# Attention and feed-forward kernel: the second query block is prepared before the first scores, and the loads are reordered

**Profile.** How to read it: one execution, slowest core, us unless ns; L and a number is a source line. 1 busy time by engine, 2 the same in 40 slices (tenths; PEclk the granted TensorE clock), 3 DMA queues, 4 the chain that set the end, 5 groups by cost and what they waited for, 6 DMA issues and landing times.

```text
span 236.1 us, 6715 instructions; the slowest of 8 cores (233.7 to 236.1 us)
## 1 busy us (share of the span) xinstructions
PE 221.6 (94%) x2568; PEld 165.4 (70%) x2568; DVE 149.4 (63%) x463; ACT 155.5 (66%) x428; POOL 90.9 (38%) x143
## 2 busy tenths in 40 slices
PE   5959898899979989999999999999999999999995
PEld 5915355556658878886578888866788886588863
DVE  2397878888776748858997867488848304800004
ACT  3394887677688858996689879885887641143410
POOL 6421689579458449973323122222231210000000
PEclk9976999999999999999999999999999999999999
DMA  6595688945743655446013300000110000110002
GB/s 133 133 242 144 163 196 192 219 127 145 184 122 136 202 160 135 133 111 159 0 47 99 83 4 3 0 3 0 49 44 4 3 0 0 47 44 3 0 0 89
DMA packets 12335, 21.01 MB, mean 89 GB/s; under 512 B 2256, under 2 KB 2512, under 8 KB 12304
## 3 DMA queue, kind: packets, MB, share of 16 engines
q1 hardware_dynamic: 12304, 20.60, 33.0%
HBM read 13.38 MB, written 2.10 MB: 66 GB/s over the span
## 4 chain that ended last, share of the span: by engine, by line
PE 72%; DVE 9%; POOL 6%; DMA 5%; issue 2%; SPq 2%; ACT 2%; POOLq 0%; DVEq 0%
PE f_bank L918 33%; PE f_bank L937 10%; PE t_bank L1021 6%; PE o_bank L965 6%; PE s_bank L1063 5%; DMA y<-in_L_ffn_w 5%; PE f_bank L989 4%; DVE masked L771 3%; PE m_bank L897 2%; POOL w_lo L514 2%; PE m_bank L873 2%; POOL w_q L507 1%; POOL probs_t L488 1%; DVE stats L814 1%; PE f_bank L946 1%
## 5 line engine op out<-in xcount | busy, mean ns | idle before, releaser
L771 DVE CUSTOM_DVE_ANT_0 masked<-s_bank,mask 128x256 f32<-128x256 f32 (+1 forms) x128 | 61.4, 485 | 17.9 <-PE s_bank L1063 15.9
L598 ACT ACTIVATE probs_t<-t_bank 128x256 f32<-128x256 f32 (+1 forms) x128 | 54.6, 436 | 9.9 <-PE t_bank L1021 9.0
L488 POOL TENSOR_SCALAR_AFFINE_SELECT probs_t<-probs_t 128x512 f32<-128x512 f32 x48 | 31.7, 675 | 65.8 <-ACT probs_t L598 65.8
L568 ACT ACTIVATE hq<-f_bank,b_sb 128x256 fp8e4<-128x256 f32 x64 | 30.4, 475 | 34.9 <-PE f_bank L918 34.7
L616 ACT ACTIVATE masked<-masked,nbias 128x256 f32<-128x256 f32 (+1 forms) x80 | 44.4, 555 | 0.8 <-DVE nbias L771 0.7
L1063 PE MATMUL s_bank<-keys,queries 96*128 96x256 f16 (+1 forms) x128 | 39.3, 308 | 5.1 <-DVE nmax L771 2.4
L1021 PE MATMUL t_bank<-queries,keys 128*128 128x128 f16 x320 | 39.4, 221 | 0.7 <-ACT queries L602 0.4
L918 PE MATMUL f_bank<-xt_hi,w_hi 128*128 128x256 f16 x256 | 38.4, 272 | 0.1
L918 PE MATMUL f_bank<-xt_lo,w_hi 128*128 128x256 f16 x256 | 38.4, 272 | 0.0
L918 PE MATMUL f_bank<-xt_hi,w_lo 128*128 128x256 f16 x256 | 38.4, 272 | 0.0
L1021 PEld LDWEIGHTS t_bank<-queries,keys 128*128 128x128 f16 x320 | 23.8, 98 | 14.7 <-issue 6.1
(11 more groups left out here) (111 smaller groups left out, 291.6 us busy)
## 6 DMA issues: line engine op xcount, KB each, us to landing
w_raw<-in_L_ffn_w SPq DMA_DIRECT2D x16, 256.0 KB, 4.3
y<-in_L_ffn_w SPq DMA_DIRECT2D x16, 256.0 KB, 3.5
x<-in_x SPq DMA_DIRECT2D x8, 256.0 KB, 5.1
ctx_sb<-in_ctx SPq DMA_DIRECT2D x8, 256.0 KB, 4.7
queries<-packed_q SPq DMA_DIRECT2D x14, 128.0 KB, 2.7
out_y<-y SPq DMA_DIRECT2D x7, 256.0 KB, 2.0
keys<-packed_k SPq DMA_DIRECT2D x12, 128.0 KB, 3.2
queries<-packed_q SPq DMA_DIRECT2D x14, 64.0 KB, 3.0
```

Of the source, the lines that this page charges most:

```text
L488: nc.gpsimd.affine_select(out=corner, in_=corner, compare_op=ALU.is_ge, fill=0.0, base=0, pattern=[[0, GRP], [-1 if before else 1, P]], ch ...
L568: nc.scalar.activation(hq[:, f, s % 2, :], f_bank[(f + 1) % 2][:, 0:HALF * P], ACT.Relu, bias=b1_sb[:, f:f + 1], saturate=False).then_inc( ...
L598: nc.scalar.activation(probs_t[:, u % PROBS, h % GRP, 0:width * P], tile[:, 0:width * P], ACT.Exp, scale=SCALE).then_inc(expt_done, 1)
L771: nc.vector.tensor_tensor_reduce(masked[:, m % 3, 0:width * P], tile[:, 0:width * P], mask[:, col:col + width * P], scale, BIG, ALU.add, A ...
```

**Old kernel.**

| quantity | before |
|---|---|
| time, median of 3 runs | 237.89 us (237.89 to 241.58) |
| the profiled execution's own time | 237.85 us |
| its span on the slowest core (eight cores: 233.7 to 236.1) | 236.1 us |
| TensorE matmuls busy | 221.6 us (94%) |
| ScalarE busy | 155.5 us (66%) |
| VectorE busy | 149.4 us (63%) |
| GpSimd busy | 90.9 us (38%) |
| mean granted TensorE clock of the eight cores | 0.983 to 1.0 |

**Reference program.**

```python
# x, ctx: (16, 512, 512), 16 heads of 32; mask: 1 where |i - j| <= 128
q = layernorm(x)                                   # per row, eps 1e-5
w = einsum('bhnd,bhmd->bhnm', heads(q), heads(ctx)) / sqrt(32)
w = w * mask - 1e9 * (1 - mask)
x = x + tanh(g_xattn) * merge(softmax(w) @ heads(ctx))
h = relu(layernorm(x) @ w1.T + b1)                 # 512 -> 2048
hq, wq, bq = fp8(h), fp8(w2), fp16(b2)             # float_quantize
x = x + tanh(g_ffn) * fp16(hq @ wq.T + bq)         # 2048 -> 512
```

**Patch.** The warm-up has 19 matmuls instead of 24. The statistics, the norm and the float16 split of query block 1 are issued ahead of slot 0, among the work on query block 0 and key block 1; its transpose moves from slot 7 (`QT_AT + 16 + 11`) to slot 1, and that of key block 2 from slot 8 to slot 6. The first loads are issued in another order (x of block 1 ahead of context block 1, and without the wait for context block 1), some later ones move to slots 5 and 9, and the four first pieces of w1 are issued in slots 0, 4, 5 and 9. The small loads have semaphores of their own. The arithmetic stays.

```diff
--- before.py
+++ after.py
@@ -69,16 +69,18 @@
 STATS1_AT, NORM1_AT, Q_HI_AT, Q_LO_AT = QT_AT - 7, QT_AT - 5, QT_AT - 4, QT_AT - 2
 KT_AT = -24
 K_HI_AT, K_LO_AT = KT_AT - 6, KT_AT - 5
-Q_LATER = {1: 11, 2: 8}
+Q_LATER, K_LATER = {1: 5, 2: 8}, {2: -2}
 
 FFN_AT = HEADS * (HALF - 1) + XT_AT + 2
 FFN1_RATE, FFN2_RATE = 8, 4
 
-WARM_UP = 24
+WARM_UP = 19
 FILLED = range(4, 16)
 LAST_SPLIT = 352
 SPREAD = 9
 W1_AT, W1_STEP = 12, 4
+W1_FIRST = (0, 4, 5, 9)
+AFTER_QUERIES, AFTER_KEYS = 5, 9
 W2_AT, W2_STEP = FFN_AT - 4, 2
 BULK_AT, BULK_STEP = 16, 8
 
@@ -91,7 +93,7 @@
 
 def key_due(t, at, blocks):
 
-    return [n for n in range(K_DIRECT, blocks) if t == at + HEADS * n]
+    return [n for n in range(K_DIRECT, blocks) if t == at + HEADS * n + K_LATER.get(n, 0)]
 
 
 def query_due(t, at, blocks):
@@ -228,7 +230,8 @@
         m_bank = bank("m_bank")
 
 
-        consts_ready, small_in = sem("consts_ready"), sem("small_in")
+        consts_ready, gates_in = sem("consts_ready"), sem("gates_in")
+        b1_in, b2_in = sem("b1_in"), sem("b2_in")
         ones_ready, nmax_ready = sem("ones_ready"), sem("nmax_ready")
         picks_landed = [sem(f"picks_landed{i}") for i in range(BLK)]
         gates_ready, b2_ready = sem("gates_ready"), sem("b2_ready")
@@ -372,26 +375,35 @@
 
         @block.sync
         def _(sp):
-            sp.dma_start(x1_of(0), x_rows[0]).then_inc(x_landed[0], 16)
-            sp.dma_start(ctx_of(0), ctx_rows[0]).then_inc(ctx_landed[0], 16)
-            for n in range(1, BLK):
+            def load_x(n):
+                sp.dma_start(x1_of(n), x_rows[n]).then_inc(x_landed[n], 16)
+
+            def load_ctx(n):
                 sp.dma_start(ctx_of(n), ctx_rows[n]).then_inc(ctx_landed[n], 16)
-                if n == 1:
-                    sp.wait_ge(ctx_landed[n], 16)
-                sp.dma_start(x1_of(n), x_rows[n]).then_inc(x_landed[n], 16)
-                if n == 1:
-                    for kb in range(2):
-                        sp.dma_start(keys[ROWS:P, kb, :, :], picks).then_inc(picks_landed[kb], 16)
-                elif n == 2:
-                    for kb in range(2, BLK):
-                        sp.dma_start(keys[ROWS:P, kb, :, :], picks).then_inc(picks_landed[kb], 16)
-
-            for i, gate in enumerate((g_xattn, g_ffn)):
-                sp.dma_start(gates[:, i:i + 1], gate.rearrange("(a n) -> a n", a=1).broadcast_to([P, 1])).then_inc(small_in, 16)
-            sp.dma_start(b1_sb[:], b1t).then_inc(small_in, 16)
-            sp.dma_start(norm2[:, 1, :], b2.rearrange("(a n) -> a n", a=1).broadcast_to([P, D])).then_inc(small_in, 16)
+
+            def load_picks(kb):
+                sp.dma_start(keys[ROWS:P, kb, :, :], picks).then_inc(picks_landed[kb], 16)
+
+            load_x(0)
+            load_ctx(0)
+            load_x(1)
+            load_ctx(1)
+            load_ctx(2)
+            load_picks(0)
+            load_picks(1)
+            load_x(2)
+            load_ctx(3)
+            load_picks(2)
 
             for t in CLOCK:
+                if t == AFTER_QUERIES:
+                    load_picks(3)
+                    for i, gate in enumerate((g_xattn, g_ffn)):
+                        sp.dma_start(gates[:, i:i + 1], gate.rearrange("(a n) -> a n", a=1).broadcast_to([P, 1])).then_inc(gates_in, 16)
+                    sp.dma_start(norm2[:, 1, :], b2.rearrange("(a n) -> a n", a=1).broadcast_to([P, D])).then_inc(b2_in, 16)
+                if t == AFTER_KEYS:
+                    load_x(3)
+                    sp.dma_start(b1_sb[:], b1t).then_inc(b1_in, 16)
 
                 for n in key_due(t, KT_AT + 2, BLOCKS):
                     if n >= K_DIRECT:
@@ -421,7 +433,7 @@
                         sp.dma_start(x1_of(n), x_rows[n]).then_inc(x_landed[n], 16)
 
                 for f in range(FT):
-                    if t == max(0, W1_AT + W1_STEP * (f - W1_STAGES) + 2):
+                    if t == (W1_FIRST[f] if f < W1_STAGES else W1_AT + W1_STEP * (f - W1_STAGES) + 2):
                         if f >= W1_STAGES:
                             sp.wait_ge(w1_lo_done, 2 * (f - W1_STAGES + 1))
                         sp.dma_start(w1_stage(f), w1t[f]).then_inc(w1_landed[f % W1_STAGES], 16)
@@ -472,7 +484,12 @@
             pool.wait_ge(veps1_done, 1)
             nc.gpsimd.tensor_tensor(rstd1[:, 0:1], veps1[:, 0:1], mhalf[:], ALU.pow).then_inc(rstd1_done, 1)
             k_lo(0)
+            pool.wait_ge(veps1_done, 2)
+            nc.gpsimd.tensor_tensor(rstd1[:, 1:2], veps1[:, 1:2], mhalf[:], ALU.pow).then_inc(rstd1_done, 1)
             k_lo(1)
+            pool.wait_ge(q_hi_done, 2)
+            nc.gpsimd.tensor_tensor(q_split[:, 1, :, 1, :], by_head(norm1[:]), q_split[:, 1, :, 0, :],
+                                    ALU.subtract).then_inc(q_lo_done, 1)
             for t in CLOCK:
 
                 for n in key_due(t, K_LO_AT, BLOCKS):
@@ -542,6 +559,8 @@
                 hs = heads_of(pairs)
                 nc.scalar.activation(q_split[:, 0, hs, 0, :], by_head(norm1[:])[:, hs], ACT.Copy).then_inc(done, 1)
             k_hi(1)
+            act.wait_ge(norm1_done, 2)
+            nc.scalar.activation(q_split[:, 1, :, 0, :], by_head(norm1[:]), ACT.Copy).then_inc(q_hi_done, 1)
             q_odd_copy(FIRST, qT_first, q_odd_first)
             k_odd_copy(0, FIRST, kT_first, k_odd_first)
             k_odd_copy(1, FIRST, kT_first, k_odd_first)
@@ -565,10 +584,12 @@
                     for f in range(FT):
                         if t == ffn1_done_at(s, f) + 1:
                             act.wait_ge(ffn1_done, s * FT + f + 1)
+                            if s == 0 and f == 0:
+                                act.wait_ge(b1_in, 16)
                             nc.scalar.activation(hq[:, f, s % 2, :], f_bank[(f + 1) % 2][:, 0:HALF * P], ACT.Relu,
                                                  bias=b1_sb[:, f:f + 1], saturate=False).then_inc(hq_done, 1)
-                if t == 12:
-                    act.wait_ge(small_in, 64)
+                if t == 20:
+                    act.wait_ge(gates_in, 32)
                     nc.scalar.activation(tg[:], gates[:], ACT.Tanh).then_inc(gates_ready, 1)
 
                 for n, g, u in unit(t, ONES_LAG + 1, BLOCKS):
@@ -655,21 +676,33 @@
                 dve.wait_ge(odd, n + 1)
                 nc.vector.tensor_copy(both(keys[2 * DH:3 * DH, n], pairs), both(keys[DH:2 * DH, n], pairs)).then_inc(done, by)
 
-            dve.wait_ge(x_landed[0], 16)
-            nc.vector.bn_stats(stats1[:, 0, :], x1_of(0)).then_inc(stats1_done, 1)
-            dve.wait_ge(stats1_done, 1)
-            nc.vector.bn_aggr(aggr1[:, 0, :], stats1[:, 0, :]).then_inc(aggr1_done, 1)
-            dve.wait_ge(aggr1_done, 1)
-            nc.vector.tensor_scalar(veps1[:, 0:1], aggr1[:, 0, 1:2], EPS, None, ALU.add).then_inc(veps1_done, 1)
-            dve.wait_ge(rstd1_done, 1)
-            nc.vector.tensor_scalar(norm1[:], x1_of(0), aggr1[:, 0, 0:1],
-                                    rstd1[:, 0:1], ALU.subtract, ALU.mult).then_inc(norm1_done, 1)
+            def early_stats(n):
+
+                dve.wait_ge(x_landed[n], 16)
+                nc.vector.bn_stats(stats1[:, n, :], x1_of(n)).then_inc(stats1_done, 1)
+                dve.wait_ge(stats1_done, n + 1)
+                nc.vector.bn_aggr(aggr1[:, n, :], stats1[:, n, :]).then_inc(aggr1_done, 1)
+                dve.wait_ge(aggr1_done, n + 1)
+                nc.vector.tensor_scalar(veps1[:, n:n + 1], aggr1[:, n, 1:2], EPS, None, ALU.add).then_inc(veps1_done, 1)
+
+            def early_norm(n):
+
+                dve.wait_ge(rstd1_done, n + 1)
+                if n > 0:
+                    dve.wait_ge(q_lo_done, n)
+                nc.vector.tensor_scalar(norm1[:], x1_of(n), aggr1[:, n, 0:1],
+                                        rstd1[:, n:n + 1], ALU.subtract, ALU.mult).then_inc(norm1_done, 1)
+
+            early_stats(0)
+            early_norm(0)
+            early_stats(1)
             dve.wait_ge(norm1_done, 1)
             for pairs, ready, done in ((FIRST, q_hi_first, q_lo_first), (SECOND, q_hi_done, q_lo_done)):
                 hs = heads_of(pairs)
                 dve.wait_ge(ready, 1)
                 nc.vector.tensor_tensor(q_split[:, 0, hs, 1, :], by_head(norm1[:])[:, hs], q_split[:, 0, hs, 0, :],
                                         ALU.subtract).then_inc(done, 1)
+            early_norm(1)
             q_even_copy(FIRST, qT_first, q_even_first)
             k_even_copy(0, FIRST, kT_first, k_even_first)
             q_third_rows(FIRST, q_even_first, q_odd_first, q_rows_first, 1)
@@ -695,8 +728,8 @@
                         ).then_inc(q_packed, 1)
                 if t == 0:
                     dve.wait_ge(consts_ready, 8)
-                if t == 14:
-                    dve.wait_ge(small_in, 64)
+                if t == 19:
+                    dve.wait_ge(b2_in, 16)
                     nc.vector.tensor_copy(b2_q[:], norm2[:, 1, :]).then_inc(b2_ready, 1)
 
```

**Effect.** Run time went up by 2.4%.

The changed kernel took 245.09 us in the median, the kernel before 238.11 us in the same series (four runs of each). The ratio is 1.0238, with a 95% interval from 1.018 to 1.0295: slower by about 2.4%.

The account below looks back on a forecast made before the run. A serial start-up chain was taken to set the time up to the first scores, with VectorE freeing the score banks in the first slots. 1.0 + 1.6 - 0.3 = 2.3 us gained gave 235.6 us, range 232.9 to 237.8 us.

Parts of the forecast that it names:

- a gain of 2.3 us: Whole kernel: 1.0 us at the start plus 1.6 us in the first slots, less 0.3 us of weight waits.
- The transposes begin 1.7 us earlier and the first scores 1.0 us earlier: Start-up: five fewer warm-up matmuls free PE at about 9.0 us; first scores at 12.7 us instead of 13.69.
- where I had put it at 10.0: Start-up: ScalarE's first copy was forecast to start at about 10.0 us instead of 10.99.
- About 2.1 us of VectorE's work leaves the first slots, 1.6 us is gained: First slots: block 1's statistics and norm, about 2.1 us, leave VectorE there; 1.6 us counted as gained.
- the term of 1.6 us: First slots: the gain counted from about 2.1 us of VectorE work on block 1 leaving them.
- The 0.5 us that I had taken off for the copy of the transposed queries: First slots: deducted from the 2.1 us because a moved copy of the transposed queries now falls in slot 2.
- I had expected that stretch to stay as long: After the first slots: PE's stretch at granted clock 0.53 would come earlier but last about as long.
- The rest follows the slots, and waits for the weight transfers take back 0.3 us: Rest of kernel: unchanged work follows the slots, most of the lead reaches the end, weight waits may cost 0.3 us.
- The term of 0.3 us: Rest of kernel: loss allowed for waits for the weight transfers.
- The way to the other side: Start: longer PE pause, earlier clock fall, low level some 3 us longer, first loads contending; kernel ends at 238.9 us.

**Why the prediction was wrong.**

The main cause of the measured outcome, 245.09 us instead of 238.11: the changed order puts six loads (a piece of w1, a quarter of the constant key rows, the two gates, b2, another piece of w1) into the one queue between the transfers of query block 1 and those of key block 2. They carry 896 KB and two bursts of 4-byte packets. On the slowest core the keys are ready at 19.6 us, are issued from 23.2 us and land at about 31 us. TensorE, which waited 0 to 1.6 us for them before (0.6 on the mean of the cores), waits 4.0 to 6.9 us, 5.6 on the mean. After that idle time it runs at its 1.2 GHz level to between 34 and 38 us. With these loads issued in slot 0 instead, and nothing else altered, the kernel took 236.40 us, ratio 0.990 (0.9866 to 0.9935), against 1.024 for the change as made.

The steps of the prediction (235.6 us, a gain of 2.3 us):

1. *The transposes begin 1.7 us earlier and the first scores 1.0 us earlier.* The first half held: the warm-up ends at 8.94 us and the transposes begin at once. The second failed. The mean start of the first scores went from 12.93 to 13.74 us. On the slowest core they went from 13.69 to 13.89 us. There VectorE waited 0.99 us for block 1's x, whose statistics began at 7.43 us, and they stand on VectorE ahead of block 0's low parts, which slid from 7.15 to 8.46 us. Then came block 1's norm, and ScalarE's split of it ended at 10.89 us, so ScalarE's first copy of queries started at 10.91 us instead of 10.99, where I had put it at 10.0. PE was given 1.7 us that the next engines could not use.

2. *About 2.1 us of VectorE's work leaves the first slots, 1.6 us is gained.* The mechanism was right and its size too small. From slot 0 to slot 15 the kernel before takes 13.94 us, the changed one 10.65: 3.3 us. Nearly all of it comes without the clock: two cores of each kernel had the full clock in all of these slots, and there they take 13.0 us before and 10.0 us after. So the term of 1.6 us measured 3.0. The 0.5 us that I had taken off for the copy of the transposed queries was no loss, as this copy lies in these slots in both kernels (at 21.00 us before, at 16.23 us after, on the slowest cores); and the copy of b2 (0.42 us), moved from slot 14 to slot 19, left them too. On the cores with a low stretch the low clock takes another 0.4 to 1.9 us before and 0.6 to 1.8 us after. On the slowest core TensorE was back at 2.4 GHz by 18 us, where the kernel before still had a granted clock of 0.53 from 18 to 22 us; I had expected that stretch to stay as long. No run has the shorter warm-up alone or the moved work alone.

3. *The rest follows the slots, and waits for the weight transfers take back 0.3 us.* This is the step that failed and turned the sign. The term of 0.3 us was for weights alone, and up to 60 us no core of the changed kernel waits for a weight; the wait that came, 5.6 us for the keys of block 2, has no term in the sum. I never read the queue of the sync engine in its new order. The rest does follow the slots: from slot 24 to slot 48 both kernels take 28.15 us. So a lag is carried to the end just as a lead is, and the lead of 2.5 us at slot 15 became a lag of 2.6 us at slot 16 and of 4.2 us at slot 24, with the low clock between them: these eight slots take 8.5 us, and 7.1 us with the same loads in slot 0, where no core waits over 0.3 us for the keys.

4. *The way to the other side: a longer pause before the first scores, a low clock of some 3 us more, contending first loads.* Its first half came about. TensorE pauses 2.0 to 2.7 us before the first scores instead of 1.6, and from 13 to 18 us six of the eight cores have a granted clock of 0.63 to 0.73, where the kernel before has 0.70 on one and 0.91 or more on the others. But it did not last: from 18 to 22 us seven cores have 0.91 or more, where the kernel before has 0.50 to 0.66 on six. The low clock that bore on the outcome came after the idle of slot 16, as its consequence, and not for the shorter warm-up: the run with the loads in slot 0 has the same 19 matmuls and is faster than the kernel before.

With the loads placed in slot 0 the sum comes out at -0.7 us for the start, 3.2 us gained by slot 15, another 0.6 us at slot 16 (the kernel before has its small wait there), and 0.8 us lost on the way to the last scores: 2.4 us in all, by -2.37 us at slot 127 and 1.0% of the time. My 2.3 us agrees with that only in the total, which is luck: the start had the wrong sign and the slots gave twice the term.

Neither the gates nor the other loads are the cause alone. With the gates alone moved behind the keys the wait fell from 5.6 to 3.7 us and the time to 242.1 us; with b2 and the key rows moved instead, to 3.1 us and 242.4 us. And with the gates, b2 and the key rows behind the keys and the two pieces of w1 in slot 0, the wait was only handed on: ScalarE and VectorE then waited 2.5 to 8.4 us for the gates and b2, at 243.6 us. With those two readers moved later, VectorE waited for the transfers of block 2's queries, at 241.8 us. What stays open is the last 0.8 us of the lag, between slots 48 and 127: on four cores of the changed kernel the granted clock between 60 and 110 us is 0.95 to 0.98, but two cores of the kernel before and four of the run with the loads in slot 0 have 0.97 there too. That run loses 0.6 us over the same slots, so most of this loss comes without the wait too, and no run isolates why.

**What to carry to other kernels.**

A queue is a schedule of its own: when loads are reordered, write down what stands ahead of each transfer that someone waits for, when it is ready, issued and landed, and who reads it next. A load that is moved back must still meet its own reader and must not stand ahead of the next urgent transfer; here every other place tried for these loads left the kernel slower than it was before the change, and the one that made it faster was the stretch in which the DMA engines had nothing to do. A lead won early is worth its full size only if the next transfer is ready as much earlier.

**What the hardware showed that I had not expected.**

Loads of 4 bytes for each of 128 partitions can be dear out of proportion. After the change 170 packets of 4 bytes fill the 3 us from 23 to 26 us at 5 GB/s in all, and the keys, b2 and a piece of w1 wait behind them; from 28 to 31 us the same core moves 305 GB/s. In the kernel before the gates were issued from 10.3 us behind a backlog of large loads. There 322 packets of 4 bytes and 121 of 64 bytes go through in the one microsecond from 15.5 to 16.5 us, at 271 GB/s with the large ones among them. So it isn't their number that costs, and what holds them up (their making, or eight cores reading the same address) isn't shown by these runs. The Trainium skill, "DMA: Bandwidth & Descriptors", section "Rules for kernel authors", advises to coalesce small transfers because those under 64 KB are mostly overhead; two such loads of half a kilobyte agree with it: set ahead of the keys in the kernel before, they cost 1.7% (243.06 us, ratio 1.013 to 1.0215).
